# Message layer of a graph network: a chunk's gathers wait for the features of the chunk one ahead instead of two ahead

### What is the reference?

```
h = relu(edge_feat @ W1 + b1)                     # per edge, 32 -> 64
w = (h @ W2 + b2).reshape(e, 4, 8, 8)             # per edge, four 8x8 weights
s_e, v_e = s[src], v[src]                         # gather of the source node's row, 32 floats
m0 = ALPHA * (einsum('ei,eio->eo', s_e * sh0[:, None], w_000)
              + C110 * einsum('eim,em,eio->eo', v_e, sh1, w_110))
m1 = ALPHA * (einsum('ei,em,eio->eom', s_e, sh1, w_011)
              + einsum('eim,eio->eom', v_e * sh0[:, None, None], w_101))
out0, out1 = segment_sum(m0, dst), segment_sum(m1, dst)   # + skip, then layernorm
```

### What does the change do?

In `gather`, for every chunk of the message layer but the first two, both waits ask for one more chunk. With n = 2i + k the waits before asked for the counts of chunks 0 to n - 2, the last reader of the same buffer among them; the waits after ask for those of chunks 0 to n - 1, whose last one reads the other buffer.

```diff
                     if layer == 0:
                         pool.wait_ge(s_sum[0], 2 * i + k - 1)
                     else:
-                        pool.wait_ge(s_ft, 2 * (2 * i + k - 1))
-                        pool.wait_ge(s_scal, 2 * (2 * i + k - 1))
+                        pool.wait_ge(s_ft, 2 * (2 * i + k))
+                        pool.wait_ge(s_scal, 2 * (2 * i + k))
                 elif layer == 0:
```

### What did one profiled run look like?

One profiled execution on the slowest core, in us unless ns is written; L12 is line 12 of the kernel. 1 busy time (PEld: TensorE's weight loads), 2 busy tenths in 40 slices (PEclk: granted clock), 3 DMA queues, 4 the chain that ended last, 5 costly groups with the idle time before them and its releaser, 6 DMA issues.

```text
span 3443.4 us, 54067 instructions
## 1 busy us (share of the span) xinstructions
PE 2646.4 (77%) x20030; PEld 2044.0 (59%) x20030; DVE 2775.5 (81%) x4344; ACT 1362.1 (40%) x1651; POOL 2379.8 (69%) x2475
## 2 busy tenths in 40 slices
PE   5799999998998877777677677677767776777676
PEld 4567676776776655555555555555555555555554
DVE  7777777777777558887888788878878887888887
ACT  2687878888888731211212112112112121211111
POOL 0777777777777477776777677767767776777672
PEclk7899999999999977777777777777777777777777
DMA  2100000100000211111111111111111111111112
GB/s 57 25 14 15 14 14 14 15 14 14 14 13 15 35 21 28 31 27 27 27 27 28 25 28 27 27 26 27 28 25 28 31 27 22 31 28 27 26 28 32
DMA packets 187965, 84.72 MB, mean 25 GB/s; under 512 B 131337, under 2 KB 174153, under 8 KB 187721
## 3 DMA queue, kind: packets, MB, share of 16 engines
q0 software_dynamic: 78336, 40.26, 7.9%
q1 hardware_dynamic: 109385, 41.08, 5.3%
HBM read 76.34 MB, written 4.81 MB: 24 GB/s over the span
## 4 chain that ended last, share of the span: by engine, by line
PE 48%; DVE 29%; ACT 9%; issue 9%; DMA 2%; DVEq 1%; POOL 1%; SPq 0%; ACTq 0%; POOLq 0%
PE ps L883 17%; DVE stage L1410 10%; PE ps L725 10%; PE ps L769 9%; ACT room L572 8%; DVE prod_all L1400 5%; PE ps L784 5%; PE ps L875 3%; DVE oh L1114 3%; PE ps L757 2%; DVE stage L1419 2%; DMA sh<-in_sh 1%; DVE stage L1384 1%; DVE prod_all L1226 1%; DVE sumT_all L1133 1%
## 5 line engine op out<-in xcount | busy, mean ns | idle before, releaser
L522 POOL DMA_INDIRECT xg<-x_table,idx x1664 | 1570.6, 944 | 649.4 <-issue 523.2
L883 PE MATMUL ps<-w2t,hT 128*128 128x256 f32 x3328 | 961.6, 447 | 296.1 <-DVE prod_all L1400 246.0
L883 PEld LDWEIGHTS ps<-w2t,hT 128*128 128x128 f32 x3328 | 736.9, 225 | 526.2 <-ACT hT L627 277.7
L522 POOL DMA_INDIRECT xg<-scaled_x_table,idx x784 | 801.1, 1022 | 341.0 <-issue 265.9
L572 ACT ACTIVATE room<-ps 128x1089 bf16<-128x1089 f32 x800 | 880.8, 1205 | 207.6 <-PE ps L769 207.1
L1410 DVE TENSOR_REDUCE stage<-prod_all 128x192 f32<-128x1536 f32 x416 | 723.7, 1741 | 0.0
L627 ACT ACTIVATE hT<-ps,b 64x512 f32<-64x512 f32 x416 | 284.2, 683 | 936.2 <-PE ps L875 808.5
L769 PE MATMUL ps<-prod_all,lane 128*128 128x363 bf16 x2640 | 561.3, 321 | 115.7 <-ACT room L572 66.5
L725 PE MATMUL ps<-oh,stage 128*64 128x76 f32 x3328 | 422.2, 312 | 296.0 <-DVE stage L1419 243.6
L1394 DVE TENSOR_TENSOR prod_all<-ps,stage 128x768 f32<-128x768 f32 x416 | 397.3, 955 | 309.3 <-PE ps L883 258.5
L725 PEld LDWEIGHTS ps<-oh,stage 128*64 128x64 f32 x3328 | 381.3, 205 | 398.8 <-DVE stage L1419 299.0
(11 more groups left out here) (141 smaller groups left out, 1255.8 us busy)
## 6 DMA issues: line engine op xcount, KB each, us to landing
efT<-in_efT SPq DMA_DIRECT2D x104, 256.0 KB
xg<-x_table,idx POOLq DMA_INDIRECT x1664
xg<-scaled_x_table,idx POOLq DMA_INDIRECT x784
sh<-in_sh SPq DMA_DIRECT2D x104, 32.0 KB
idx<-in_src SPq DMA_DIRECT2D x104, 8.0 KB, 1.7
idx<-in_src SPq DMA_DIRECT2D x98, 4.0 KB
scaled_x_table<-room SPq DMA_DIRECT2D x2, 784.0 KB, 7.6
x_table<-x_sb SPq DMA_DIRECT2D x7, 224.0 KB, 4.5
```

Source lines behind the costliest of these rows:

```text
L522: pool.indirect_dma_start(rows[k][:, t, :], None, table, bass.IndirectOffsetOnAxis(ap=idx[k][:, t:t + 1], axis=0),).then_inc(s_g[layer][k] ...
L883: mm = pe.matmul(ps_w[j % 2][:, t, :], hT[j % 2][:, t * P:(t + 1) * P], w2t[:].rearrange("p c o i -> p (c o i)"), start=True, stop=True)
```

### How fast was the old version?

| what | value |
|---|---|
| time, median of 3 runs (lowest to highest) | 3446.6 us (3445.51 to 3449.51) |
| profiled execution: own time, span | 3445.28 us, 3443.4 us |
| VectorE (DVE) busy | 2775.5 us, 81% |
| TensorE (PE) busy | 2646.4 us, 77% |
| GpSimd (POOL) busy | 2379.8 us, 69% |
| ScalarE (ACT) busy | 1362.1 us, 40% |
| chain that ended last, by engine | PE 48%, DVE 29%, ACT 9%, issue 9%, DMA 2%, POOL 1% |
| gathers of the message layer (line 522) | 1664, mean 944 ns, 1570.6 us busy |

### What was predicted before the run?

A closed loop of GpSimd wake, gathers, landing and scalars was to set the pace at 24.0 us a chunk instead of 21.1: 102 x (24.0 - 21.1) = 296 us on 3446.6 gives 3742 us, range 3665 to 3825 us.

### Faster or slower?

The kernel now needs 7.9% more time.

The changed kernel takes 3720.8 us (median of 8 runs, 3715.31 to 3723.61) against 3446.88 us for the kernel before in the same comparison: a ratio of 1.0792, 95% interval 1.078 to 1.0803, or 274 us more.

What follows compares the result with a forecast made beforehand.

Steps and rivals of the forecast that it cites:

- closed loop: Message layer: wake 0.8 us, 18.72 us of gathers, last gather 0.94, landing 2.2, scalars 1.2; about 23.9 us a turn.
- The strongest way to no slowdown: GpSimd's gathers: the 0.30 us between them vanishes, turn 19.2 us, time about 3447 us; chance of within 0.2%: 0.03.
- the last gather and its landing: End of each chunk's gathers: 0.94 us for the last gather, then its landing, estimated at 2.2 us.
- the turns that aren't ordinary: Message-layer loop: an occasional slow issue lifts the turn from about 23.9 to 24.0 us.

### Why was the prediction right?

**The main cause.** The later wait ties each chunk's gathers to the features of the chunk just ahead, and those need gathers of their own. Issue, landing, scalars and wake, which ran beside VectorE's work on another chunk, now follow each other. One ordinary turn of that loop measures 0.78 + 18.72 + 2.38 + 1.20 = 23.08 us, against the 20.44 us at which VectorE, fed by TensorE, went before, with the same busy time on TensorE and VectorE in both. Over all 103 steps from the first to the last chunk the average went from 21.11 to 23.77 us, and 103 x 2.66 = 274 us is as much as the measured difference between 3446.88 and 3720.8 us.

**The mechanism: right.** The prediction said that a closed loop would replace VectorE as the pace, that it would be wake, 18.72 us of gathers, landing and scalars, and that VectorE's and TensorE's work would fit beside it. In the chain of work that ended last GpSimd went from 1% to 34%. When the first gather of each chunk was freed from the new wait, the ordinary turn fell by 1.21 us on average, close to the 1.248 us from one gather to the next, and the kernel took 3617.5 us; with four freed it took 3448.9 us, the old time within 0.1%. When a half of VectorE's reduction was left out, 333 us of work, the changed kernel gained 22 us, while the kernel before gained 99 us. The fit holds for ordinary turns only: six turns, in which TensorE and VectorE also normalise finished rows, took 30.7 us, and there their work set the length.

**The strongest way to no slowdown: not so.** It was that the 0.30 us between gathers belongs to a full queue and vanishes once GpSimd starts from rest. GpSimd does start from rest in each chunk, after 3.4 us idle, and its second gather still follows 1.25 us after the first.

**The sizes: 296 us forecast, 274 measured.** Two terms were off, and they partly cancel.

- The mis-sized term is the last gather and its landing: 0.94 us to issue and then an estimated 2.2 us, 3.14 us together. Measured, the data are in use 2.38 us after the gather's start; the median landing is 2.4 us, and the issue's own 0.94 us lies inside it. That is 0.76 us too much in each turn. The 2.2 us, set near the 1.7 us of a small load, were close to the 2.4 us, but they were counted from the end of the issue instead of its start. The Trainium skill, "DMA: Bandwidth & Descriptors", section "Anatomy of one DMA — SWDGE (gpsimd) path", gives some 2.0 us of fixed time for a DMA issued from GpSimd. The trace's 2.4 us from the start of the issue is nearer to that than 3.14 us would have been.
- The other is the turns that aren't ordinary, for which the prediction had 0.1 us a turn. Of 101 turns 12 held a pause of GpSimd and took 25.0 us, and 6 held the normalisation of finished rows (two of them a pause as well) and took 30.7 us. Against 23.09 us that is (12 x 1.9 + 6 x 7.6) / 101 = 0.68 us a turn. The 21.1 us of before was an average with such chunks in it, while the 24.0 us set against it was an ordinary turn with a small allowance.

With both put right the average turn is 23.09 + 0.68 = 23.8 us and the loss 102 x (23.8 - 21.1) = 275 us. With the landing alone put right it would have been 102 x (23.24 - 21.1) = 218 us, 56 short of what was measured: that the forecast came within 22 us is luck in part.

### What carries over to other kernels?

With two buffers, the wait that frees a buffer has to name that buffer's own last reader; if it names the reader of the chunk after, the two buffers work as if there were one, since the transfer of a chunk and the reading of it become a loop. To price such a wait, add up the loop (wake, issue, landing, use) from the trace and set it against the pace of the engine that binds now: only the excess is paid, and letting a few transfers ahead, here four of sixteen, is enough to get under it. Compare averages with averages, and count a landing from the start of the issue.

### What did the runs show of the hardware?

GpSimd issues a gather of 128 rows of 128 bytes every 1.248 us, 0.94 us of it busy, and no faster after rest than in full flow (1.25 us after 3.44 us of idle). That makes 19.97 us a chunk, and in the kernel before this lay only half a microsecond under VectorE's 20.44 us: with VectorE's reduction halved there the kernel gained 99 us and was then bound by GpSimd's issue.

GpSimd makes a pause of about 2.2 us once in seven chunks, that is 112 gathers, before and after the change alike. With a lead of one chunk it is largely hidden; in the loop it lengthens its turn from 23.1 to 25.0 us. With one gather let ahead it fell between the freed gather and the first held one, and the wait there didn't hide it: such a turn took 24.6 us instead of 21.9. What it is, no run here shows.

TensorE's granted clock was on average 0.75 of full speed in the turn before and 0.72 in the turn after, and its busy time for the 68 matmuls was 14.97 and 14.95 us: the longer rests cost it nothing that these rows show.
